# Histogram of source nodes on TensorE: stationary and moving one-hots exchanged, the counts turned once at the end

**Profile.** How to read it: one execution, slowest core, us unless ns; L and a number is a source line. 1 busy time by engine, 2 the same in 40 slices (tenths; PEclk the granted TensorE clock), 3 DMA queues, 4 the chain that set the end, 5 groups by cost and what they waited for, 6 DMA issues and landing times. The chain is left out here.

```text
span 5620.1 us, 78431 instructions
## 1 busy us (share of the span) xinstructions
PE 4311.7 (77%) x14997; PEld 2470.6 (44%) x14997; DVE 3905.2 (69%) x12181; ACT 2127.5 (38%) x7094; POOL 4147.2 (74%) x4276
## 2 busy tenths in 40 slices
PE   8777777877788788777888877777777767777773
PEld 7433333353333335333333354544444545555442
DVE  8566666666666665666666667887877778887888
ACT  4100000020000002000000078888888688888884
POOL 8677777777777777777777757777777477777775
PEclk7777777687766667776666678888888888888887
DMA  2443333333333333433333354444444344443445
GB/s 87 121 112 105 105 106 105 105 109 106 105 105 106 106 105 96 136 106 106 105 106 106 105 165 110 109 110 109 110 109 122 111 110 110 110 109 109 110 111 173
DMA packets 309577, 625.10 MB, mean 111 GB/s; under 512 B 85322, under 2 KB 180408, under 8 KB 309080
## 3 DMA queue, kind: packets, MB, share of 16 engines
q0 software_dynamic: 192928, 530.18, 33.4%
q1 hardware_dynamic: 109800, 88.52, 5.0%
q10 hardware_dynamic: 6384, 1.39, 0.2%
HBM read 573.24 MB, written 47.33 MB: 110 GB/s over the span
## 5 line engine op out<-in xcount | busy, mean ns | idle before, releaser
L1156 PE MATMUL main<-ring,oh 128*128 x4992 | 2311.2, 581 | 648.3 <-ACTq L868 612.2
L706 POOL DMA_INDIRECT ring<-conv_tab,csrc x2346 | 2221.4, 947 | 749.5 <-issue 425.2
L1449 DVE TENSOR_TENSOR acc<-acc,main 128x264 f32 (+2 forms) x4160 | 1753.9, 422 | 980.3 <-PE main L1156 911.1
L718 POOL DMA_INDIRECT ring<-attn_tab,sidx x1664 | 1602.1, 963 | 549.5 <-issue 364.5
L1156 PEld LDWEIGHTS main<-ring,oh 128*128 128x128 f32 x4992 | 1105.3, 263 | 1851.4 <-issue 1788.9
L1259 PE MATMUL main<-ring,oh 128*128 128x264 f32 x3328 | 1238.8, 487 | 116.9 <-ACT ring L993 96.2
L1443 DVE TENSOR_SCALAR oh<-iota,dloc 128x128 f32<-128x128 f32 x2505 | 817.1, 326 | 162.0 <-DVE acc L1449 75.8
L993 ACT ACTIVATE ring<-ring 128x64 f32<-128x64 f32 x3328 | 908.1, 341 | 0.0
L1259 PEld LDWEIGHTS main<-ring,oh 128*128 128x128 f32 x3328 | 610.9, 226 | 293.1 <-DVE ring L1795 212.4
L971 ACT ACTIVATE oh<-iota,dloc 128x128 f32<-128x128 f32 x1664 | 528.0, 392 | 2.4 <-DMA attn_tab<-oh 2.4
L1795 DVE TENSOR_TENSOR ring<-ring 128x128 f32<-128x128 f32 x1664 | 477.6, 292 | 46.3
(11 more groups left out here) (216 smaller groups left out, 2978.5 us busy)
## 6 DMA issues: line engine op xcount, KB each, us to landing
ring<-conv_tab,csrc POOLq DMA_INDIRECT x2346, 2.7
ring<-attn_tab,sidx POOLq DMA_INDIRECT x1664
ring<-attn_tab SPq DMA_DIRECT2D x14, 896.0 KB, 8.6
conv_tab<-oh SPq DMA_DIRECT2D x12, 896.0 KB, 4.0
flag_room<-start_rows SPq DMA_DIRECT2D x416, 8.0 KB
flag_room<-end_rows SPq DMA_DIRECT2D x416, 8.0 KB
x_tab<-acc SPq DMA_DIRECT2D x7, 896.0 KB
oh<-x_tab SPq DMA_DIRECT2D x7, 896.0 KB
```

Of the source, the lines that this page charges most:

```text
L706: pool.indirect_dma_start(ring3[:, c % U, 0:C], None, conv_tab[k], bass.IndirectOffsetOnAxis(ap=csrc[:, c:c + 1], axis=0)).then_inc(gather ...
L718: pool.indirect_dma_start(ring3[:, j, 0:TW], None, attn_tab[l], bass.IndirectOffsetOnAxis(ap=sidx[:, i * GB * G + j:i * GB * G + j + 1], a ...
L1156: nc.tensor.matmul(main[s % 4][:, 0:width], oh[:, (s % OHR) * P:(s % OHR + 1) * P], ring[:, bass.ds(slots[s % 8], width)], start=True, sto ...
L1449: nc.vector.tensor_tensor(a, a, main[k][:, 0:width], ALU.add).then_inc(added, 1)
```

**Starting point.**

| what | value |
|---|---|
| time, median of 3 runs | 5633.75 us (5633.53 to 5636.12) |
| profiled execution, its own time | 5621.86 us |
| its span | 5620.1 us |
| TensorE matmul / VectorE / ScalarE / GpSimd busy | 4311.7 / 3905.2 / 2127.5 / 4147.2 us |
| mean granted TensorE clock | 0.763 |
| products of the histogram (L1051) | 800, from 12.6 to 112.0 us |
| first gather of the first hop (L706) | 164.93 us |

**Task.**

```python
h = jnp.maximum(_layernorm(x, axis=-1), 0.0)
out_deg = jax.ops.segment_sum(ones, src, num_segments=N)      # a histogram of src
in_deg = jax.ops.segment_sum(ones, dst, num_segments=N)
out_norm = jnp.clip(out_deg, 1.0, None) ** (-0.5)
in_norm = jnp.clip(in_deg, 1.0, None) ** (-0.5)
for i in range(3):
    h = h * out_norm[:, None]
    h = jax.ops.segment_sum(h[src], dst, num_segments=N)
    h = h * in_norm[:, None]
    h = h @ W[i] + b[i]
    ...
x = x + h
...                                                           # two attention layers follow
```

**Modification.** The products of the histogram take the high one-hots (49 columns) as the stationary operand and the low ones (128 columns) as the moving one, so that PSUM holds `psad[high, low]`. When the histogram is closed, VectorE copies these 49 x 128 counts to SBUF, TensorE transposes them once to 128 x 49 in another PSUM bank, and VectorE forms `onorm` from there. The transpose stands in TensorE's order between the close of the histogram and the next row tile. The order of everything else is the same.

```diff
-            nc.tensor.matmul(psad[0:LOW, 0:HIGH], zero_b[:, 0:LOW], zero_b[:, 0:HIGH], start=True, stop=False,
+            nc.tensor.matmul(psad[0:HIGH, 0:LOW], zero_b[:, 0:HIGH], zero_b[:, 0:LOW], start=True, stop=False,
                              skip_group_check=True).then_inc(products_done, CR)
...
                 for j in range(HB):
-                    mm = nc.tensor.matmul(psad[0:LOW, 0:HIGH], oh_lo[:, i % 2, :, j], oh_hi[:, i % 2, :, j], start=False,
+                    mm = nc.tensor.matmul(psad[0:HIGH, 0:LOW], oh_hi[:, i % 2, :, j], oh_lo[:, i % 2, :, j], start=False,
                                           stop=False, skip_group_check=True)
                 mm.then_inc(hist_done, 1)
...
-            nc.tensor.matmul(psad[0:LOW, 0:HIGH], zero_b[:, 0:LOW], zero_b[:, 0:HIGH], start=False, stop=True,
+            nc.tensor.matmul(psad[0:HIGH, 0:LOW], zero_b[:, 0:HIGH], zero_b[:, 0:LOW], start=False, stop=True,
                              skip_group_check=True).then_inc(hist_done, 1)
+            pe.wait_ge(counts_read, 2)
+            nc.tensor.transpose(psb[:, 2 * P:2 * P + HIGH], nb[0:HIGH, 0:P], ident[0:HIGH, 0:HIGH]).then_inc(counts_sum, 1)
             tile(t)
...
             dve.wait_ge(hist_done, 2 * NH + 3)
             dve.wait_ge(chunk_rows_in, 48)
+            nc.vector.tensor_copy(nb[0:HIGH, 0:P], psad[0:HIGH, 0:LOW]).then_inc(counts_read, 1)
             nc.vector.tensor_scalar(crowf, csrc[:, :], float(N - 1), None, ALU.min).then_inc(rowsf_ready, 1)
             dve.wait_ge(ln_stats, NT)
             link(nc.vector.tensor_scalar(rstd[:, :], stat3[:, :, 1], 1.0 / C, EPS, ALU.mult, ALU.add))
-            nc.vector.tensor_scalar(onorm[:, :], psad[:, 0:NT], 1.0, None, ALU.max).then_inc(norm_in, 1)
+            dve.wait_ge(counts_sum, 2)
+            nc.vector.tensor_scalar(onorm[:, :], psb[:, 2 * P:2 * P + HIGH], 1.0, None, ALU.max).then_inc(norm_in, 1)
```

**Outcome.** Change in run time: +1.8%.

The changed kernel takes 5735.65 us (median of 8 runs, 5732.15 to 5740.8) against 5633.64 us of the kernel before (8 runs, 5628.36 to 5637.57): 1.0182 times as long, 95% interval 1.0171 to 1.0194, or 102 us more.

The account below looks back on a forecast made before the run. The prediction took VectorE to bound the histogram and TensorE the end of the preparation after it. Its terms, +0.6 us round trip and -0.9 us clock, gave -0.3 us in 5633.75: 5633.4 us, range 5628 to 5641.

Parts of the forecast that it names:

- The round trip of the counts: Ahead of the first row tile after the histogram: last product to VectorE, copy, turn, two handovers; +0.6 us of idle TensorE.
- VectorE bounds the histogram: In the histogram, VectorE needs 2.30 us a batch against TensorE's 2.06 us, so VectorE, not TensorE, sets the pace.
- Neither 128 nor 49 moving columns at the higher clock set the pace: In the histogram's batches, 2.04 to 2.06 us at either clock; exchanging operands takes nothing from VectorE.
- The way to a slower kernel: In the histogram, load and stream not overlapping at half clock: 3.2 us a batch, 5661 us; slower by over 0.2% had 7%.
- The clock: Behind the histogram, 128 moving columns bring the full clock sooner; half of up to 1.7 us is counted, -0.9 us.
- The norms' second wait: After the histogram, the wait for the turned counts lies on VectorE, which has slack until 160 us: nothing.

**Why the prediction was wrong.**

The forecast was 5633.4 us, no difference; the kernel took 5735.65 us against 5633.64.

**Main cause.** Streaming the 128 low one-hots costs 232 ns a product, because they lie 20 bf16 elements (40 bytes) apart in SBUF, while 49 high ones at the same distance cost 93 ns: 1.8 to 1.9 ns for every moving column. With the moving elements side by side, and everything else of the change in place, a product took 92 ns and the kernel 0.9993 times (0.9983 to 1.0003) the time of the kernel before. At 8 bytes apart a product took 121 ns, at 16 bytes 232 ns, as at 40. Swapping the operands moved the longer strided row from the load to the stream. A batch of 20 rose to 4.6 us, over the 2.2 us in which VectorE delivers one, and TensorE became the bound.

**The sum as measured.** The first six batches and the tiles between them: the seventh batch starts at 56.70 instead of 36.80 us, +19.9 us. By an estimate from the paces 16.7 of these are the six batches (6 x 20 x 139 ns); the rest is a start 0.5 us later and tiles of which more ran at the lower clock. The 34 batches from there on: (213.40 - 56.70) / 34 = 4.61 us each against (112.14 - 36.80) / 34 = 2.22 us, +81.4 us. The round trip of the counts: +0.9 us. Together 102.2 us, against 102.0 in the times.

**Point by point.**

- "VectorE bounds the histogram": right for the kernel before (TensorE waited 17.1 us for one-hots there, VectorE 0.9 us for TensorE). It held only because 20 x 93 ns = 1.9 us stayed under VectorE's 2.2 (put at 2.30 in the forecast), a margin of 16%, and the change multiplied the 93 by 2.5.
- "Neither 128 nor 49 moving columns at the higher clock set the pace": this is the step that failed. The trace of the kernel before held the warning: a batch took 2.04 us at the full and 2.06 us at half the granted clock. The prediction concluded that the columns did not matter. What follows is only that the array's clock did not matter, and exchanging operands was put at no cost to the batches. 49 columns are 20 ns at 2.4 GHz and 41 ns at 1.2 GHz, and the pace was 93, so something else was being paid per product, and it should have been named before the operands were exchanged. It scaled with the moving columns: 93 ns with 49, 232 ns with 128.
- The way to a slower kernel was named (load and stream not overlapping at the lower clock) but with the wrong mechanism and size: 160 ns a product, of which 107 were 128 columns at 1.2 GHz and 55 a load that no row shows, 5661 us. The overlap held. With only the 49 stationary elements side by side the pace stayed at 229 ns, so the load was hidden. The stream alone was 232 ns.
- The clock: the full clock was expected sooner behind the histogram, for -0.9 us. It did not come sooner. The granted clock was 0.50 at 100 to 120 us, as in the kernel before up to the close of its histogram, 0.79 at 218 to 220 us and 1.00 behind that, some 5 us after the close, where the kernel before had it some 3 us after. The term measured nothing: from the next row tile to the first gather both kernels took 52.75 us. With the moving elements side by side, and also 8 bytes apart, the granted clock was 1.00 from 40 us to the histogram's end; in the changed kernel it fell to 0.50.
- The round trip of the counts: forecast 0.6 us, measured 0.93 - 0.04 = 0.9 us. The norms' second wait, for the turned counts, cost nothing visible.

**Sixteen bytes.** In the changed kernel a product took 121 ns with its moving elements 8 bytes apart, where two share 16 bytes, and 232 ns with them 16 or 40 bytes apart. In the Trainium skill, the note on cachelines in "SBUF — State Buffer" (section "Door 1: The DMA port swizzle") gives SBUF 16-byte lines, with full bandwidth from two hits in a line on and a penalty where each access goes to a new one. The runs agree on the 16 bytes. They do not agree that two hits give full speed: 121 ns stand against at most 92 ns side by side in the same kernel, and 57 ns once the stationary elements were side by side too. The measurement decides; each line cost 1.8 to 1.9 ns.

**The stationary side.** 128 strided columns were loaded within 61 ns, while 49 needed 92 ns. In the kernel before with its moving elements side by side a product took 61 ns, and a batch hardly followed the granted clock (1.36 us at 1.00, 1.43 us at 0.50); in the changed kernel with the same edit a product took 92 ns, and 57 ns once the 49 stationary elements lay side by side as well. In the Trainium skill, "TensorE: Matmul & The Clock Gate", section "Weight-path perf modes — Fast Weight Load (FWL) and DoubleRow", the fast load works for 128 weight columns of a type other than fp32, in four chunks of 32 columns. An estimate from that page's chunks and the 1.9 ns measured here is 32 x 1.9 = 61 ns. The trace has the same number; that the load is what set those 61 ns is not shown, as in no run the 128 stationary columns lay side by side. So the 128-wide operand was cheap as the stationary one, even strided, and the exchange gave that up.

**What to carry to other kernels.**

Before exchanging stationary and moving operands, look at the step between the elements of the one that will stream: a row of 128 bf16 columns with 16 bytes or more between elements cost 232 ns here. Side by side it took 92 ns, and 57 ns with the stationary operand side by side too. A pace that is the same at both levels of the granted clock is not the array's; find what it counts (columns, lines, instructions) before the change scales it. And a bound on another engine hides such a price only up to its margin, so write the margin down: here 1.9 of 2.2 us.

**What was not expected of the hardware.**

GpSimd stood still for a long time while VectorE worked without a gap. In the kernel before with its moving elements side by side, VectorE never waited for TensorE between 44 and 99 us, and one GpSimd scaling of 128 x 256 elements, 1.13 us at its shortest, is recorded with 64.4 us (spans on GpSimd are rough, but its next instruction starts only at 102.05 us). In the kernel before the median was 2.18 us, and in the changed kernel, where VectorE waited 95.6 us for TensorE, 1.14 us: the slower histogram gave GpSimd its time back, which brought nothing, as TensorE set the end. In the Trainium skill, "SBUF — State Buffer", section "Terms", VectorE and GpSimd share a port pair that is held for a whole instruction, the loser standing still. That GpSimd stood still agrees with this, but one VectorE instruction of that stretch took 1.47 us at most, so GpSimd would have had to lose the pair again and again for 64 us, which no run here shows. It also stays open why it happened in that kernel alone: with both operands of the changed kernel side by side VectorE was busy 20.00 of 20.00 us at 40 to 60 us as well, and GpSimd's median scaling took 2.05 us.
